# A selective state recurrence laid out as 8 channels x 16 states on the partitions

**Profile.** How to read it: one execution, slowest core, us unless ns; L and a number is a source line. 1 busy time by engine, 2 the same in 40 slices (tenths; PEclk the granted TensorE clock), 3 DMA queues, 4 the chain that set the end, 5 groups by cost and what they waited for, 6 DMA issues and landing times.

```text
span 1076.3 us, 15410 instructions
## 1 busy us (share of the span) xinstructions
PE 843.8 (78%) x4448; PEld 451.1 (42%) x4448; DVE 814.6 (76%) x1586; ACT 548.7 (51%) x2246; POOL 370.2 (34%) x201
## 2 busy tenths in 40 slices
PE   5566699799677479979967549979987657987994
PEld 2122365466323245546522225455642214554662
DVE  1999584588899947468999966556889995756783
ACT  3542274388653045548854207536875412823782
POOL 2355222243144421334234333124414542233420
PEclk9788699799888669989989858997998875987997
DMA  6000000000000000000000000000000000000000
GB/s 225 0 1 0 10 2 1 1 1 6 1 1 0 20 12 2 1 1 2 6 0 1 10 22 1 2 1 1 1 6 0 1 10 1 1 1 1 2 2 10
DMA packets 2824, 9.83 MB, mean 9 GB/s; under 512 B 336, under 2 KB 720, under 8 KB 2512
## 3 DMA queue, kind: packets, MB, share of 16 engines
q1 hardware_dynamic: 2736, 8.78, 2.5%
HBM read 7.73 MB, written 1.05 MB: 8 GB/s over the span
## 4 chain that ended last, share of the span: by engine, by line
PE 45%; DVE 25%; issue 22%; ACT 4%; POOL 2%; DVEq 0%; ACTq 0%; POOLq 0%
PE ps L477 12%; DVE h L968 8%; PE ps L488 6%; PE ps L501 4%; PE ps L569 3%; DVE d_bx L960 2%; PE ps L606 2%; PE ps L334 2%; PE ps L406 2%; DVE prob_T L1040 2%; PE ps L403 2%; PE ps L460 2%; ACT prob L765 2%; PE ps L444 1%; PE ps L405 1%
## 5 line engine op out<-in xcount | busy, mean ns | idle before, releaser
L765 ACT ACTIVATE prob<-ps,n_max 128x120 f32<-128x120 f32 (+1 forms) x768 | 268.2, 385 | 29.2 <-DVE n_max L1032 29.2
L1233 POOL TENSOR_TENSOR k_exp<-k_T,const_w 128x960 f32<-128x960 f32 (+1 forms) x92 | 173.5, 1905 | 277.5 <-ACT k_T L721 201.7
L1221 POOL TENSOR_TENSOR hc<-h,c_s 128x1024 f32<-128x1024 f32 x60 | 148.3, 2472 | 246.9 <-DVE h L968 246.9
L477 PE MATMUL ps<-k_exp,q_T 128*128 128x480 f32 (+1 forms) x384 | 213.4, 642 | 15.6 <-ACT q_T L729 8.6
L968 DVE TENSOR_TENSOR_SCAN h<-d_a,d_bx 128x1024 f32<-128x1024 f32 x64 | 212.2, 3320 | 0.0
L1032 DVE TENSOR_REDUCE n_max<-ps 128x4 f32<-128x480 f32 (+1 forms) x192 | 127.7, 665 | 102.0 <-PE ps L477 100.3
L412 PE MATMUL ps<-hc,const_w 128*128 128x512 f32 x240 | 152.1, 767 | 59.6 <-POOL hc L1221 59.1
L765 ACT ACTIVATION_READ_ACCUMULATOR prob<-ps,n_max 128x1 f32 x768 | 176.2, 229 | 0.0
L488 PEld LDWEIGHTS ps<-const_w,prob 128*120 128x120 f32 (+1 forms) x768 | 90.7, 141 | 115.2 <-ACT prob L765 65.0
L1040 DVE COPY prob_T<-ps 120x512 f32<-120x512 f32 (+1 forms) x192 | 130.6, 680 | 10.5 <-PE ps L501 5.1
L488 PE MATMUL ps<-const_w,prob 128*120 128x128 f32 (+1 forms) x768 | 121.4, 282 | 6.5 <-ACT prob L765 5.3
(11 more groups left out here) (140 smaller groups left out, 1141.3 us busy)
## 6 DMA issues: line engine op xcount, KB each, us to landing
rest_w<-rest_w_dram SPq DMA_DIRECT2D x1, 2888.0 KB, 14.9
x_pad<-x_pad_dram SPq DMA_DIRECT2D x4, 262.0 KB, 2.7
x<-x_tok_dram SPq DMA_DIRECT2D x4, 256.0 KB, 2.7
out_dram<-x SPq DMA_DIRECT2D x4, 256.0 KB, 2.1
sel<-sel_dram SPq DMA_DIRECT2D x1, 768.0 KB, 8.3
mamba_w<-mamba_w_dram SPq DMA_DIRECT2D x1, 691.0 KB, 4.1
u<-conv_rep_dram SPq DMA_DIRECT2D x1, 512.0 KB, 5.2
ctx_T<-ctx_T_dram SPq DMA_DIRECT2D x4, 120.0 KB, 2.6
```

Source lines behind the costliest of these rows:

```text
L477: nc.tensor.matmul(S[k % NS][:, 0:HQ * keys], q_T[:, s * LEN:(s + 1) * LEN], k_exp[s % 2][:, q * HQ:(q + 1) * HQ, 0:keys], start=True, sto ...
L765: ex = nc.scalar.activation(prob[k % NP][:, h_, 0:keys], S[k % NS][:, h_ * keys:(h_ + 1) * keys], ACT.Exp, bias=n_max[k % NP][:, h_:h_ + 1 ...
L1221: nc.gpsimd.tensor_tensor(hc[n % NM][:, :, :], h[n % NM][:, :, :], c_s[n % NM][:, :].unsqueeze(1).to_broadcast([128, HALVES, TOK]), ALU.mu ...
L1233: nc.gpsimd.tensor_tensor(*masked_k(s, half, 2, ATTN[a]["keys"]), ALU.mult).then_inc(at[a, "km"], 1)
```

**Old kernel.**

- Time, median of 3 runs: 1081.92 us (1080.11 to 1085.45)
- Span of the profiled execution: 1076.3 us
- TensorE busy: 843.8 us (78%)
- VectorE busy: 814.6 us (76%)
- ScalarE busy: 548.7 us (51%)
- GpSimd busy: 370.2 us (34%)
- The scan on VectorE (L968), 64 of them: 212.2 us, 3320 ns each
- The multiply ahead of it on VectorE (L960), 64: 76.2 us, 1195 ns each
- The product with C on GpSimd (L1221), 60: 148.3 us, 2472 ns each
- The sum of the states on TensorE (L412), 240 records: 152.1 us

**Computes.**

```python
def step(h, inp):
    dt_t, B_t, C_t, x_t = inp
    dA = jnp.exp(dt_t[..., None] * A)                      # (B, 256, 16)
    dBx = dt_t[..., None] * B_t[:, None, :] * x_t[..., None]
    h = dA * h + dBx
    y = jnp.einsum('bdn,bn->bd', h, C_t)
    return (h, y)
...
y = jnp.swapaxes(ys, 0, 1) + xconv * Dp
out = jnp.einsum('bld,ed->ble', y * jax.nn.silu(z), W_out)
```

**Modification.** The partitions now hold 8 channels x 16 states. A unit is 8 channels with all their states, 512 columns wide, and a group has 32 units. dt and u of 8 channels are spread to 128 partitions by an fp32 matmul each, from the 32 rows in which the channels lie, with a matrix of zeros and ones. The decay is made in place in the PSUM bank in which the spread dt lies, and the scan reads it there. B and C come out of their projections already repeated for all 8 channels, once a group. The states are summed by matmuls with a matrix of 128 x 32; four units write to the four column groups of one bank. The zero for the first token now comes by setting dt to zero there, outside of the range that is exponentiated. The last state is no longer multiplied on VectorE, and the skip and the gate are done half by half, the first half inside the recurrence.

```diff
-PARTS = 3
+CHAN = 128 // STATE
+ROWS = 32 // CHAN
+GRP = 4
+UNITS = HALVES * ROWS * GRP
...
-NBC = 2
-Y_LAG = 2
-NM = 3
-SUMS = STATE - 1
+ND, NU, NM, NHC = 3, 2, 3, 8
...
-        d_a = [sb(f"d_a{i}", [128, HALVES, SG, LEN]) for i in range(NM)]
-        d_bx = [sb(f"d_bx{i}", [128, HALVES, TOK]) for i in range(NM)]
-        h = [sb(f"h{i}", [128, HALVES, TOK]) for i in range(NM)]
-        c_s = [sb(f"c_s{i}", [128, TOK]) for i in range(NM)]
-        hc = [sb(f"hc{i}", [128, HALVES, TOK]) for i in range(NM)]
+        d_bx = [sb(f"d_bx{i}", [128, TOK]) for i in range(NM)]
+        h = [sb(f"h{i}", [128, TOK]) for i in range(NM)]
+        hc = [sb(f"hc{i}", [128, TOK]) for i in range(NHC)]
...
-        MBB, MCB = [ps[:, i, :] for i in (6, 0)], [ps[:, i, :] for i in (7, 4)]
+        DREP, UREP = [ps[:, i, :] for i in (6, 0, 1)], [ps[:, i, :] for i in (7, 4)]
...
-        SPREAD, DECAY, INPUT, SCAN = (1, 1, 4), (0, 3), (1, 2), 4
-
-        DT, ABS = (3, 4), (6, 7)
+        SPREAD, DECAY, INPUT, SCAN = (1, 1), (1, 3), (1, 2), 4
+
+        DT, ABS, PROJ_C, TAKE_C = (3, 5), (6, 7), 2, 4
 
         SOFTPLUS_EXP, SOFTPLUS_LOG = (4, 8), (12, 16)
-        PART_BC, DELTA, DELTA_X = (2, 6, 10, 14), (18, 22), (26, 30)
-
-        F_HIDDEN, F_RELU, F_OUT, F_ADD, F_SEED, F_NORM = (1, 2, 4, 5), (4, 5, 7, 8), 9, 10, 14, 13
-        FIRST_KV = 13
+        DELTA, DELTA_X = (18, 22), (26, 30)
+
+        F_HIDDEN, F_RELU, F_OUT, F_ADD, F_SEED, F_NORM = (2, 5, 8, 11), (4, 7, 10, 13), 16, 19, 25, 24
+        Y_HALF = 24
...
-            def project_bc(g):
-
-                w_bc3 = W("w_bc3").rearrange("p (j r) -> p j r", j=HALVES)
+            def project_bc(g, i):
+
+                w = W("w_c" if i else "w_b").rearrange("p (j r) -> p j r", j=HALVES)
+                if i:
+                    pe.wait_ge(m_bc, g * 2 + 1)
                 for j in range(HALVES):
-                    mm = nc.tensor.matmul(MBC[0:PARTS * 2 * STATE, :], w_bc3[:, j, :], xconv[:, j, :],
-                                          start=(j == 0), stop=(j == HALVES - 1))
+                    mm = nc.tensor.matmul(MBC, w[:, j, :], xconv[:, j, :], start=(j == 0), stop=(j == HALVES - 1))
                 mm.then_inc(m_xdbl, 1)
 
             def project_dt(g, j):
 
                 pe.wait_ge(m_dtlow, g + 1)
                 if j == 1:
-                    pe.wait_ge(m_bcraw, g + 1)
+                    pe.wait_ge(m_bc, g * 2 + 2)
                 nc.tensor.matmul(MDT[j], W("w_dt")[:, j * 128:(j + 1) * 128], dt_low[:, :],
                                  start=True, stop=True).then_inc(m_dtpre, 1)
 
 
-            def spread_bc(g, n):
-
-                if n == 0:
-                    pe.wait_ge(m_bc, g + 1)
-                if n >= NBC:
-                    pe.wait_ge(m_dbx, g * STATE + n - NBC + 1)
-                nc.tensor.matmul(MBB[n % NBC], sel[:, n, :], bc[:, :], start=True, stop=True).then_inc(m_bb, 1)
-                if n >= NBC:
-                    pe.wait_ge(m_cs, g * STATE + n - NBC + 1)
-                nc.tensor.matmul(MCB[n % NBC], sel[:, STATE + n, :], bc[:, :], start=True, stop=True).then_inc(m_cb, 1)
+            def spread_unit(g, i):
+
+                j, b, r = i // (ROWS * GRP), i // GRP % ROWS, i % GRP
+                rows = slice(32 * r, 32 * r + 32)
+                onto = W("spread")[rows, b * 128:(b + 1) * 128]
+                if i % (ROWS * GRP) == 0:
+                    pe.wait_ge(m_dtz, g * 2 + j + 1)
+                if i >= ND:
+                    pe.wait_ge(m_h, g * UNITS + i - ND + 1)
+                nc.tensor.matmul(DREP[i % ND], onto, dt[rows, j, :], start=True, stop=True,
+                                 tile_position=(32 * r, 0)).then_inc(m_drep, 1)
+                if i >= NU:
+                    pe.wait_ge(m_dbx, g * UNITS + i - NU + 1)
+                nc.tensor.matmul(UREP[i % NU], onto, u[rows, j, :], start=True, stop=True,
+                                 tile_position=(32 * r, 0)).then_inc(m_urep, 1)
+
+            def gather_batch(g, n):
+
+                j, b = divmod(n, ROWS)
+                for r in range(GRP):
+                    pe.wait_ge(m_hc, g * UNITS + n * GRP + r + 1)
+                    mm = nc.tensor.matmul(MY[32 * r:32 * r + 32, j, :], W("gather")[:, b * 32:(b + 1) * 32],
+                                          hc[(n * GRP + r) % NHC][:, :], start=(b == 0), stop=(b == ROWS - 1),
+                                          tile_position=(0, 32 * r))
+                mm.then_inc(m_y, 1)
...
-                def add_y(n):
-                    pe.wait_ge(m_hc, g * SUMS + n + 1)
-                    for j in range(HALVES):
-                        mm = nc.tensor.matmul(MY[:, j, :], ident, hc[n % NM][:, j, :], start=(n == 0), stop=(n == SUMS - 1))
-                    mm.then_inc(m_y, 1)
-
-                first = NBC
-                if before is None:
-                    for n in range(NBC):
-                        spread_bc(g, n)
-                else:
+                first = 0
+                if before is not None:
                     first = len(SPREAD)
                     pe.wait_ge(xT_ready[4], before * SG + SG)
-                for n in range(SUMS + Y_LAG):
-                    if first <= n + NBC < STATE:
-                        spread_bc(g, n + NBC)
-                    if n >= Y_LAG:
-                        add_y(n - Y_LAG)
+                for i in range(first, UNITS):
+                    spread_unit(g, i)
+                    if i % GRP == GRP - 1 and i >= 2 * GRP - 1:
+                        gather_batch(g, i // GRP - 1)
                     if before is not None:
                         for f in range(FFN_TILES):
-                            if F_HIDDEN[f] == n:
+                            if F_HIDDEN[f] == i:
                                 ffn_hidden(before, f)
-                        if n == F_OUT:
+                        if i == F_OUT:
                             ffn_out(before)
-                    if n == FIRST_KV:
-                        if before is None:
-                            pe.wait_ge(rest_in, 16)
-                        keys_and_values("x0", g, 0).then_inc(kv0, 1)
+                if before is None:
+                    pe.wait_ge(rest_in, 16)
+                pe.wait_ge(m_h, g * UNITS + UNITS)
+                keys_and_values("x0", g, 0).then_inc(kv0, 1)
+                gather_batch(g, UNITS // GRP - 1)
...
-            def decay_and_c(g, n):
-
-                if n == 0:
-                    act.wait_ge(m_dt, g * 2 + 2)
-                if n >= NM:
-                    act.wait_ge(m_h, g * STATE + n - NM + 1)
-                dt_s = dt[:, :, :].rearrange("p j (s t) -> p j s t", s=SG)
-                for j in range(HALVES):
-                    da = nc.scalar.activation(d_a[n % NM][:, j, :, 1:], dt_s[:, j, :, 1:], ACT.Exp,
-                                              scale=neg_a[:, j * STATE + n:j * STATE + n + 1])
-                da.then_inc(m_da, 1)
-                act.wait_ge(m_cb, g * STATE + n + 1)
-                if n >= NM:
-                    act.wait_ge(m_hc, g * SUMS + n - NM + 1)
-                nc.scalar.copy(c_s[n % NM][:, :], MCB[n % NBC]).then_inc(m_cs, 1)
+            def decay(g, i):
+
+                act.wait_ge(m_drep, g * UNITS + i + 1)
+                d = DREP[i % ND].rearrange("p (s t) -> p s t", s=SG)[:, :, 1:]
+                nc.scalar.activation(d, d, ACT.Exp, scale=neg_a[:, i:i + 1]).then_inc(m_da, 1)
...
-            def part_bc(g, part):
-
-                if part == 0:
-                    dve.wait_ge(m_bcraw, g + 1)
-                    ins = nc.vector.tensor_copy(bc[:, :], bc_raw[:, :])
-                else:
-                    dve.wait_ge(m_part, g * (len(PART_BC) - 1) + part)
-                    if part == 1:
-                        ins = nc.vector.tensor_tensor(bc_r1[:, :], bc_raw[:, :], bc[:, :], ALU.subtract)
-                    elif part == 2:
-                        link(nc.vector.tensor_copy(bc_mid[:, :], bc_r1[:, :]))
-                        ins = nc.vector.tensor_tensor(bc_r2[:, :], bc_r1[:, :], bc_mid[:, :], ALU.subtract)
-                    else:
-                        nc.vector.tensor_copy(bc[32:64, :], bc_mid[32:64, :])
-                        ins = nc.vector.tensor_copy(bc[64:96, :], bc_r2[64:96, :])
-                ins.then_inc(m_bc if part == len(PART_BC) - 1 else m_part, 1)
...
+                dve.wait_ge(m_u, g * 2 + j + 1)
+                nc.vector.memset(dt[:, j, :].rearrange("p (s t) -> p s t", s=SG)[:, :, 0:1], 0.0).then_inc(m_dtz, 1)
+
+
+            def d_bx_of(g, i):
+                dve.wait_ge(m_urep, g * UNITS + i + 1)
+                if i == 0:
+                    dve.wait_ge(m_bc, g * 2 + 1)
+                if i >= NM:
+                    dve.wait_ge(m_h, g * UNITS + i - NM + 1)
+                nc.vector.tensor_tensor(d_bx[i % NM][:, :], UREP[i % NU], b_rep[:, :], ALU.mult).then_inc(m_dbx, 1)
+
+            def scan(g, i):
+
```

(176 more changed lines are left out.)

11 lines of the change are left out of this document (1 added, 10 removed).

**Predicted.** TensorE was to bound the recurrence at 2.1 to 2.2 us a unit: 13 to 25 us saved, some 10 us back, 16 us saved at the ends, about 30 us off 1081.9, giving 1052 us, range 1015 to 1098.

**Outcome.** Change in run time: +14.5%.

The changed kernel is slower: 1236.36 us, median of 4 runs (1233.81 to 1246.2), against 1081.01 us for the kernel before in the same comparison. The ratio is 1.145, 95% interval 1.140 to 1.150. The profiled execution has a span of 1235.5 us, 159.2 us more than before.

A forecast was written before the change was run, and what follows sets the result against it.

The forecast's parts named there:

- The scan no longer waits for GpSimd: Recurrence, VectorE: a decay read from PSUM spares the scan the wait; 512 columns cost about 1.8 us instead of 2.3 us.
- TensorE becomes the limit: Recurrence: spreads and a quarter of a gather take TensorE 2.0 us a unit, above VectorE's 1.8 us.
- A unit takes 2.1 to 2.2 us at a granted clock of 0.87: Recurrence: against 2.3 us before; over 32 units and four groups, 13 to 25 us saved.
- The price of two spreads, 1.8 us: TensorE, each unit: one fp32 matmul of 512 columns put at about 0.9 us, two needed to spread.
- The way to slower: Recurrence: scan still waits for GpSimd, or lower clock lasts longer; 2.6 us a unit, about 1105 us; slower: 0.24.
- Row-tiled matmuls: TensorE, each unit: two spreads counted at 0.9 us each, 1.8 us; overlap was assumed only for the column-tiled gather.
- The feed-forward layer in TensorE's way: Recurrences of three groups: the previous group's four hidden products, 3.6 us, stand in TensorE's way; some 10 us back.
- The ends: End of each recurrence: the last product (3.18 us) and the skip go; some 4 us a group, 16 us saved.
- The sum: Whole kernel: savings in units and at the ends, less the feed-forward cost, put at about 30 us off 1081.9.

**Why the prediction was wrong.**

The prediction was 1052 us, with a range of 1015 to 1098 us; the kernel took 1236.36 us, against 1081.01 us before.

A unit of 8 channels takes 3.24 us, where the same 512 columns, half a state, took about 2.3 us in the kernel before, and TensorE is busy for 11.17 us of the 12.97 us of four units.

- **The scan no longer waits for GpSimd: right.** The prediction said that a decay in PSUM spares the scan the wait. The scan took 1.21 us for 512 columns right beside a GpSimd product, where it had taken 3.54 to 3.63 us for 1024. From the start of one multiply (0.69 us) to that of the next, with a scan between them, VectorE took 1.74 us (61.36 to 63.10) where it did not wait; 1.8 us a unit was predicted. VectorE's busy time fell by 91 us. The Trainium skill, "SBUF — State Buffer", section "SBUF: two separate sides", has the port pair that VectorE and GpSimd share as an exclusive lock, which a VectorE instruction takes if both of its inputs lie in SBUF; by that rule one input in PSUM frees the scan, and the trace agrees.
- **TensorE becomes the limit: right.** The multiply waits 209.8 us for the spread of u, and the chain that ended last has 70% in TensorE, where it had 45%.
- **A unit takes 2.1 to 2.2 us at a granted clock of 0.87: this is the step that failed.** The clock was read from a stretch in which TensorE worked mostly on 96 and 128 rows, and carried over to work on 32 rows. It was 0.50. The price of two spreads, 1.8 us, was high even for the full clock, since four of them took 1.99 us where the clock was 1.00; at the lower clock four took 3.88 us. In four units TensorE was busy for 11.17 us and waited for VectorE for 1.80 us. The 11.17 us halved, and the 1.80 us beside it, would be 7.4 us for four units, 1.85 us each (an estimate from these figures). It is a best case, as VectorE alone needs 1.74 us a unit and each spread of dt waits for a scan. Over 128 units that is (3.24 - 1.85) x 128 = 178 us, more than the whole loss of 155 us: with the full clock granted, the kernel would take at best about 1058 us by this estimate. No kernel was run that shows it. The Trainium skill, "TensorE: Matmul & The Clock Gate", section "What's actually happening", has the lower clock as the resting state that activity of the array releases. The trace agrees where the work was mostly on 128 rows: in the kernel before, 0.94 and 1.00 followed on 4.00 us of it. It does not where the work was spreads on 32 rows: in the changed kernel 15.68 us of them without a gap, and a gather behind them, left the clock at 0.50.
- **The way to slower was named, with too small a price.** A lower clock "for longer" was put at 2.6 us a unit and about 1105 us. The lower clock for nearly all of the stretch meant 3.24 us and 1236 us, outside of the range.
- **Row-tiled matmuls were charged one behind the other.** They overlap in pairs: four in 3.88 us and not 6.8 us. This error went the other way; without the overlap the kernel would be slower still. But only part of the spreads overlap: in the next two units a spread of dt waited for a scan, and the four took 5.42 us. The prediction had no term for that.
- **The feed-forward layer in TensorE's way: the right direction, mis-sized.** It was put at 3.6 us a group. Four hidden matmuls at 1.86 us (a record pair of 2.08 us, the next matmul starting 0.2 us before its end) and the output's 4.9 us (374.34 to 379.22) are 12.3 us of TensorE's time at the lower clock. The recurrences that hold this layer lost 39.5 us where the first one, without it, lost 25.0 us.
- **The ends: a small gain, over-sized.** From the last scan's end to the output projection was 9.1 us in group 0 and is 6.7 us. 2.4 us a group were saved, not 4.
- **Not foreseen: 7.8 us at the end of the kernel.** The last feed-forward layer has one bank for its hidden values where it had two, so each hidden matmul behind the first waits for ScalarE: from 1210.60 to 1221.48 after, 10.9 us, against 6.06 us before. Three waits of 0.86 us are 2.6 us of that; the rest goes with the lower clock, granted 0.50 from 1206 to the end. Its output runs at that clock too.

- **The sum was rounded up.** The terms (13 to 25 us saved in the units, 10 us back, 16 us at the ends) add up to 19 to 31 us saved; "about 30 us" took the upper end. Against a miss of 184 us this is nothing.

That the lower clock doubles the spreads' time, and that TensorE sets the unit's time with it, is shown, by the same instructions at both clocks in one trace and by who waits for whom. What the kernel would take at the full clock is an estimate. Why the clock stays low is not shown: that it is the 32 rows rests on what stood ahead of each fall and rise in two traces, not on a run that changed the rows alone.

**What to carry to other kernels.**

If the price at the lower clock exceeds what the bounding engine takes now (here 3.24 us against 2.3 us), the change hangs on the clock. The part of the change that did pay, an operand of the scan in PSUM beside a busy GpSimd (1.21 us for 512 columns against 3.54 us for 1024), deserves a way that costs TensorE less.

**What was not expected of the hardware.**

- TensorE busy without a gap for 15.68 us on matmuls of 32 rows, and for 1.87 us more on a gather into 32 columns, kept a granted clock of 0.50; in the kernel before, 4.00 us of work, most of it on 128 x 128, was followed by 0.94 and then 1.00.
- One matmul on 128 x 128 right behind a gather was followed by 1.00 for less than 4 us, and the spreads behind it did not hold that clock.
- Row-tiled fp32 matmuls on neighbouring groups of 32 rows overlap though each is one of a pair with its own waits: four in 1.99 us at the full clock and in 3.88 us at the lower, and in 5.42 us at the lower where one of them waited for a scan.
